# Four graph layers over a dense adjacency: the batch end reordered, two rows re-laid in memory and three more turned by VectorE

## The chip, the core and the metric

The kernel runs on one core of one Trainium2 chip. The metric is device microseconds of one execution. Before the change three runs gave 2345.05 us as median (2344.67 to 2345.7).

## The reference, cut to what matters

For each of 8 graphs there are 2048 nodes with 64 features and a dense 2048x2048 adjacency. Four layers follow one another, each with its residual and a layer norm:

```python
x = ln(x + L0(x, adj))   # Ws = 0.5*(adj + adj^T); K = Ws*sigmoid(U U^T); deg = K.sum(-1); d = rsqrt(deg)
                         # w_scale * (K * d[:,None] * d[None,:]) @ x
x = ln(x + L1(x, adj))   # three GCN layers, hidden 128: h = relu(adj @ (h W + b)), then h Wout + bout
x = ln(x + L2(x, adj))   # ((adj @ x) / colsum(adj)) @ Wn + x @ Ws + bias
x = ln(x + L3(x, adj))   # adj + I, scaled by rowsum^-0.5 on both sides, times x @ W, relu
```

All of it is in float32. L0 needs the adjacency and its transpose; L1 to L3 need the transpose as the moving operand of TensorE.

## The kernel before

**Tiles.** A graph's adjacency is 16 rows of blocks ("row I" below is 128 lines of 2048 numbers, 1 MB). `adjT` holds the whole transpose in on-chip memory: `adjT[:, j, I*128:(I+1)*128]` is block (I, j) transposed. Four slots (`rows`) and four `work` tiles of 1 MB each hold rows and intermediate tiles. The layers run after one another for a graph, and the kernel loops over the 8 graphs.

**Two ways to transpose a row.** (a) TensorE: `flip_row` (L441) transposes the 128x128 blocks of a row into PSUM, and ScalarE's `keep_row` (L715) copies them to `adjT`. (b) VectorE: the load itself (`load_turned`, L319, four DMAs, 128-byte pieces) swaps 32x32 blocks, and one VectorE transpose of 32x32 squares (`turn_row`, L934) finishes the row. From the second graph on, rows 0 to 3 (in the slots) and row 4 (in a work tile, `EXTRA`) take way (b), listed in `TURNED` (L62). Rows 5 to 15 take way (a), in the order `T_ORDER`: 5 to 11, then 15, 14, 13, 12. Of rows 5 to 7 the first 4 blocks and of rows 8 to 15 the first 8 blocks are left out (`LEFT`, L68); they are flipped later, during L0 (`flip_late`, L471; `LATE_AT` says after which tile), 19 units of 4 blocks.

**The end of a graph.** It is the place of the change. L3 is a product over four groups of 512 nodes (`narrow`, L486: 32 matrix instructions a group). `first_two` (L576) runs groups 0 and 1 interleaved in steps of four rows of features (`ys`), as these become ready; groups 2 and 3 follow. A row of the next graph may enter `adjT` only when the group that reads its columns is finished. VectorE waits for groups 0 and 1, turns rows 0, 1 and 2, then turns row 3 and row 4 inside the norms of groups 0 and 1 (L1156 to L1167). TensorE puts the flips of rows 5 to 8 between the products of group 3 (`FLIP_AFTER`, L84), and rows 9 to 11 and 15 to 12 behind them (L685). The small products `post_L3` (L664) feed VectorE's `sum_L3` (L1180), `variance` (L912) and `normalise` (L921); the power -0.5 in between is GpSimd's.

**The start of the next L0.** Tile i handles row J = 15-i: `add_row` forms row J plus transposed row J, columns 0 to 1023 on GpSimd (L1218) and 1024 to 2047 on VectorE (L932); TensorE forms logits, ScalarE the sigmoid, VectorE multiplies (`weigh`, L943). For tile 0 VectorE's part is split: columns 1024 to 1535 once row 11 is in `adjT`, then its first half is weighed, group 3 of the old graph is summed and normed, and only after all rows are in `adjT` come columns 1536 to 2047, tile 1 and the second half (`begin_first_tile`, L952 and L1221; `batch`, L975).

**Queues.** All DMAs are issued by SyncE in program order (L315 to L424). A load into a slot waits there until the slot's last row has been turned or flipped (L333 to L336), so the row loads of the next graph are issued one by one at the batch end. The loads of rows 1, 2, 0 wait for the end of the wide layers (the last two products of L1, L405), row 3 for L1's norm.

**The first graph** takes all rows by way (a). SyncE issues rows 0 to 4, then 21 small loads of weights and biases, then the features, then rows 5 to 15.

## Time and profile before

| | |
|---|---|
| median of three runs | 2345.05 us |
| the profiled execution | 2343.44 us, of which the span is 2341.7 us |
| TensorE / VectorE / ScalarE / GpSimd busy | 94% / 79% / 57% / 31% |
| one graph | some 288 us |
| granted clock, mean | 0.978 |

The page of the profile gives busy shares, the span in 40 slices, the chain of work that ended last, and the costliest groups. TensorE is busy nearly everywhere, so the shares say little; what counts is the chain, and the timelines of the engines over one batch end. All batch ends look alike; the one between the fourth and the fifth graph, at 1154 to 1210 us, is used.

### The profile page before, as it was taken

Reading aid. Unit: us, or ns where it says so; the run is one execution under the profiler, and the core shown is the slowest. Engines: PE = TensorE matmul, PEld = TensorE weight load, DVE = VectorE, ACT = ScalarE, POOL = GpSimd, SP = SyncE. Lnnn points to the kernel's source line nnn. Section 1 sums busy time; section 2 is a strip of 40 time slices with the busy share of each in tenths; the row PEclk is TensorE's granted clock in tenths of the full one; section 3 lists DMA queues with packets and bytes.
Section 4 is the critical chain, followed back from the end, with each engine's and each line's share of the span. In section 5 each row is a group of like instructions: output and inputs, shape, how many; then the busy total and the mean of one; then the engine's idle time right before and its main releaser. Section 6 shows DMA issues by size and latency. Waiting matters only on the chain.

```text
span 2341.7 us, 30686 instructions
## 1 busy us (share of the span) xinstructions
PE 2193.2 (94%) x10753; PEld 1254.2 (54%) x10800; DVE 1843.7 (79%) x3848; ACT 1336.0 (57%) x1692; POOL 732.2 (31%) x601
## 2 busy tenths in 40 slices
PE   6899988999889998899988999889998899988998
PEld 5358542584526844268452684527744277442763
DVE  2989669995799958999579995798857988589884
ACT  6677247771577715777067761667617675176750
POOL 1800338003370034700346003550036401374022
PEclk8999999999999999999999999999999999999999
DMA  7700465004650047400574005730157202571000
GB/s 271 223 1 1 73 220 180 1 1 81 227 165 1 1 82 247 145 1 1 91 256 127 1 7 115 250 101 1 19 119 258 78 1 33 119 267 37 1 1 10
DMA packets 391117, 223.13 MB, mean 95 GB/s; under 512 B 365878, under 2 KB 366772, under 8 KB 373940
## 3 DMA queue, kind: packets, MB, share of 16 engines
q1 hardware_dynamic: 390964, 221.16, 33.9%
q8 instruction: 88, 1.44, 0.2%
q14 instruction: 65, 0.53, 0.1%
HBM read 216.79 MB, written 4.19 MB: 94 GB/s over the span
## 4 chain that ended last, share of the span: by engine, by line
PE 69%; DVE 21%; DMA 4%; ACT 2%; issue 2%; POOL 1%; POOLq 0%; DVEq 0%
PE ps L489 26%; DVE work L949 10%; PE ps L501 10%; PE ps L503 9%; PE ps L502 9%; DVE work L932 5%; DMA rows<-in_adj 4%; PE ps L453 3%; PE ps L515 3%; PE ps L605 3%; PE ps L593 1%; PE ps L525 1%; DVE xa L925 1%; POOL rstd L1204 1%; PE ps L467 1%
## 5 line engine op out<-in xcount | busy, mean ns | idle before, releaser
L1078 DVE TENSOR_TENSOR adj_lo<-adjT,adj_hi 128x1024 fp32r<-128x1024 f32 x512 | 613.7, 1222 | 70.8 <-PE ps L503 37.4
L800 ACT ACTIVATE adj_hi<-adjT 128x1024 fp32r<-128x1024 f32 x512 | 540.9, 1060 | 171.4 <-PE ps L503 171.4
L1204 POOL TENSOR_TENSOR rstd<-var,neghalf 128x4 f32<-128x4 f32 (+1 forms) x136 | 139.8, 1028 | 1410.9 <-DVE var L919 1323.4
L501 PE MATMUL ps<-adj_hi,msg_hi 128*128 128x512 f32 x1024 | 408.9, 399 | 1.0
L503 PE MATMUL ps<-adj_hi,msg_lo 128*128 128x512 f32 x1024 | 399.2, 390 | 0.0
L502 PE MATMUL ps<-adj_lo,msg_hi 128*128 128x512 f32 x1024 | 398.8, 389 | 0.0
L1218 POOL TENSOR_TENSOR work<-rows,adjT 128x1024 f32<-128x1024 f32 x128 | 302.5, 2363 | 76.3 <-DMA rows<-in_adj 76.1
L774 ACT ACTIVATE work<-ps 128x512 f32<-128x512 f32 x96 | 57.2, 596 | 466.7 <-PE ps L489 403.1
L949 DVE SCALAR_TENSOR_TENSOR work<-ps,work 128x1024 f32<-128x1024 f32 x256 | 305.8, 1222 | 18.2 <-ACT ps L729 13.4
L729 ACT ACTIVATE ps<-ps 128x1024 f32<-128x1024 f32 x256 | 259.3, 1016 | 104.9 <-PE ps L467 104.8
L525 PE MATMUL ps<-work,xs 128*64 128x512 f32 x1024 | 258.5, 610 | 9.2 <-ACT xs L749 9.2
L489 PE MATMUL ps<-adjT,xo 128*64 128x512 f32 x1024 | 234.8, 615 | 19.5 <-DVE xo L1036 19.5
L489 PE MATMUL ps<-adjT,xa 128*64 128x512 f32 x1024 | 230.3, 597 | 1.4 <-DVE xa L925 1.4
L489 PE MATMUL ps<-adjT,work 128*64 128x512 f32 x1024 | 231.2, 597 | 0.0
L932 DVE TENSOR_TENSOR work<-rows,adjT 128x1024 f32<-128x1024 f32 (+1 forms) x136 | 170.3, 1257 | 68.8 <-ACT adjT L721 43.3
L501 PEld LDWEIGHTS ps<-adj_hi,msg_hi 128*128 128x128 f32 x1024 | 192.4, 188 | 45.7 <-issue 6.0
L503 PEld LDWEIGHTS ps<-adj_hi,msg_lo 128*128 128x128 f32 x1024 | 192.2, 188 | 40.7
L502 PEld LDWEIGHTS ps<-adj_lo,msg_hi 128*128 128x128 f32 x1024 | 192.6, 188 | 39.0 <-issue 1.9
L1204 POOL TENSOR_TENSOR dl<-deg,neghalf 128x1 f32<-128x1 f32 x128 | 174.3, 1361 | 77.8 <-DVE deg L987 77.2
L467 PE MATMUL ps<-umov,ustat 128*128 128x512 bf16 x465 | 147.9, 396 | 51.0 <-DVE work L949 38.4
L721 ACT ACTIVATE adjT<-ps 128x512 f32<-128x512 f32 (+2 forms) x186 | 118.0, 673 | 106.8 <-PE ps L453 106.3
L453 PE MATMUL ps<-ident,rows 128*128 128x128 f32 x864 | 130.5, 303 | 40.3 <-DMA rows<-in_adj 33.0
(97 smaller groups left out, 2392.1 us busy)
## 6 DMA issues: line engine op xcount, KB each, us to landing
rows<-in_adj SPq DMA_DIRECT2D x132, 1024.0 KB, 5.1
rows<-in_adj SPq DMA_DIRECT2D x112, 256.0 KB, 4.7
rows<-in_adj SPq DMA_DIRECT2D x24, 768.0 KB, 4.7
rows<-in_adj SPq DMA_DIRECT2D x32, 512.0 KB, 3.7
work<-in_adj SPq DMA_DIRECT2D x28, 256.0 KB, 4.6
xa<-in_x SPq DMA_DIRECT2D x32, 128.0 KB, 2.5
half_sums<-work SPq DMA_DIRECT2D x256, 0.5 KB, 2.1
out_x<-xb SPq DMA_DIRECT2D x32, 128.0 KB, 8.1
```

Of the source, the lines that this page charges most:

```text
L489: last = pe.matmul(ps[o * C:(o + 1) * C, bank, :], feats[:, k + o, :], adjT[:, k + o, g * GN:(g + 1) * GN], start=(k == 0), stop=(k + 2 == T))
L501: pe.matmul(ps[:, g, :], msg_hi[:, k, :], adj_hi[:, h, o, :], start=(k == 0), stop=False)
L502: pe.matmul(ps[:, g, :], msg_hi[:, k, :], adj_lo[:, l, o, :], start=False, stop=False)
L503: last = pe.matmul(ps[:, g, :], msg_lo[:, k, :], adj_hi[:, h, o, :], start=False, stop=(k + 1 == T))
L525: last = pe.matmul(ps[o * C:(o + 1) * C, half, :], xs[:, i % 2, :], work[:, WORK_OF[i % WORKS], g * GN:(g + 1) * GN], start=(i == 0), stop ...
L729: act.activation(ps[:, bank:bank + 2, :], ps[:, bank:bank + 2, :], ACT.Sigmoid).then_inc(sigmoid_done, 1)
L800: act.activation(adj_hi[:, n % HI_SLOTS, :, :], piece(n), ACT.Copy).then_inc(hi_ready, 1)
L932: return dve.tensor_add(work[:, WORK_OF[i % WORKS], lo:hi], rows[:, K_slot(J), lo:hi], adjT[:, J, lo:hi])
L949: dve.scalar_tensor_tensor(part, ps[:, bank:bank + 2, :].rearrange("p a n -> p (a n)"), 0.5, part, ALU.mult, ALU.mult, accum_out=kpart[:, ...
L1078: dve.tensor_sub(adj_lo[:, n % LO_SLOTS, :, :], piece(n), adj_hi[:, n % HI_SLOTS, :, :].bitcast(fp32)).then_inc(lo_ready, 1)
L1204: pool.tensor_tensor(dst, base, neghalf[:, 0:cols], ALU.pow).then_inc(done, 1)
L1218: pool.tensor_add(work[:, WORK_OF[i % WORKS], 0:POOL_COLS], rows[:, K_slot(J), 0:POOL_COLS], adjT[:, J, 0:POOL_COLS]).then_inc(pool_added, 1)
```

## The change

- Row 5 (`SPLIT`) is turned by VectorE too. It lies in two halves of 64 lines each, one in `xo` and one in the second half of `work[1]`; it is loaded together with row 3.
- Rows 6 and 7 (`RELAID`) are copied from memory to memory by `relay` with the 32x32 block swap, eight DMAs issued at the beginning of the wide layers. At the batch end an ordinary load brings blocks 4 to 15 of them into slots 0 and 1, and VectorE turns these. Their first 4 blocks stay late.
- `TURNED` has eight rows (0 to 3, 6, 7, 4, 5), TensorE flips rows 8 to 15. 18 late units in place of 19.
- The slots are assigned anew (`K_slot`, `T_slot`).
- L3's groups 0 and 1 are interleaved by `L3_ORDER`, in which group 0 ends earlier. VectorE turns rows 0 to 3 when group 0 is finished and rows 6 and 7 when group 1 is finished, ahead of the first `sum_L3`; row 4 and row 5 are turned inside the norms of groups 0 and 1.
- Flips: rows 8 and 9 behind group 2, rows 10 and 11 in group 3, rows 15 to 12 behind it. `post_L3` sits at other places, and ScalarE's order follows.
- Of rows 14, 13 and 12 only the right halves are loaded in turn; the left halves ("late left halves") are three DMAs behind row 12's, and the first readers wait for them (`left_loaded`).
- GpSimd's addition for tile 1 waits until the old graph's last group is normed.
- In the first graph rows 0 to 5 and the features are loaded first, then the other rows and left halves, and the 21 small loads last; the waits for them move behind L0. The setting of `xo`'s last column to 1 is done in every graph, on 16 numbers a partition.

```diff
-    TURNED = [*range(SLOTS), EXTRA]
+    SPLIT = SLOTS + 1
+    RELAID = [SPLIT + 1, SPLIT + 2]
+    TURNED = [*range(SLOTS), *RELAID, EXTRA, SPLIT]
-    LEFT = [0] * 5 + [G] * 3 + [2 * G] * 8
+    LEFT = [0] * 6 + [G] * 2 + [2 * G] * 8
-    LATE_AT = [(0, 0), (2, 3), (1, 2)] + [(1, 1)] * 4 + [(1, 0)] * 3 + [(0, 0)] * (T - 10)
+    LATE_AT = [(0, 0), (2, 3), (1, 2)] + [(1, 1)] * 4 + [(1, 0)] * 2 + [(0, 0)] * (T - 9)
-    L3_POST_AFTER = [(2, 4), (3, 0), (3, 8)]
-    FLIP_AFTER = {(3, 0): FIRST, (3, 4): FIRST + 1, (3, 8): FIRST + 2, (3, 12): FIRST + 3}
+    L3_ORDER = [(0, 0), (1, 0), (2, 0), (0, 1), (1, 1), (3, 0), (2, 1), (3, 1)]
+    L3_POST_AFTER = [(2, 2), (3, 2), (3, 10)]
+    FLIP_AFTER = {(2, 14): (8, 10), (3, 2): (10, 11), (3, 6): (11, 12)}
+    FIRST_BARE = 12
+        split_row = [xo[:, :, :].rearrange("p t c -> p (t c)"), work[:, 1, HALF:N]]
+        relaid = nc.dram_tensor("relaid", [len(RELAID), P, N], fp32, kind="Internal").ap()
...
+            def relay(b):
+                if b > 1:
+                    sp.wait_ge(row_turned, (b - 1) * len(TURNED))
+                for i, I in enumerate(RELAID):
+                    load_turned(b, I, relaid[i], relaid_ready)
             def load_T(b, I):
+                source = rows_of(b, I)
+                if b and I in RELAID:
+                    sp.wait_ge(relaid_ready, b * len(RELAID) * Q_DMAS * DMA)
+                    source = relaid[RELAID.index(I)]
...
-                at = 0 if I >= T - SLOTS else LEFT[I] * P
-                sp.dma_start(rows[:, T_slot(I), at:N], rows_of(b, I)[:, at:N]).then_inc(row_loaded[T_slot(I)], DMA)
+                at = 0 if I == T - 1 else LEFT[I] * P
+                sp.dma_start(rows[:, T_slot(I), at:N], source[:, at:N]).then_inc(row_loaded[T_slot(I)], DMA)
+            def load_lefts(b):
+                for I in range(T - 2, T - SLOTS - 1, -1):
+                    sp.dma_start(rows[:, T_slot(I), 0:LEFT[I] * P], rows_of(b, I)[:, 0:LEFT[I] * P])\
+                        .then_inc(left_loaded[I - (T - SLOTS)], DMA)
...
                 if not last:
+                    relay(b + 1)
                     sp.wait_ge(tile_used, b * 2 * TILES + 2 * TILES)
                     for I in (1, 2, 0):
                         load_T(b + 1, I)
                     sp.wait_ge(x_ready, b * X_ALL + X_L2)
                     load_T(b + 1, SLOTS - 1)
+                    load_split(b + 1)
...
-                    for I in T_ORDER[FIRST:NT]:
+                    for I in T_ORDER[SPLIT + 1:NT]:
                         load_T(b + 1, I)
+                    load_lefts(b + 1)
...
+                for q, g in L3_ORDER:
+                    pe.wait_ge(ys_ready, b * NG + (q + 1))
+                    for k in range(q * G, (q + 1) * G, 2):
+                        last = narrow(g, g, ys, k)
...
-                dve.transpose(adjT[:, :, I * P:(I + 1) * P],
-                              T_row(I).rearrange("p (j n) -> p j n", n=P)).then_inc(row_turned, 1)
+                dve.transpose(adjT[:, LEFT[I]:T, I * P:(I + 1) * P],
+                              T_row(I)[:, LEFT[I] * P:N].rearrange("p (j n) -> p j n", n=P)).then_inc(row_turned, 1)
...
                 dve.wait_ge(adjT_ready, b * N1 + 2 * NT)
+                dve.memset(xo[:, :, C - 1:C], 1.0)
                 add_columns(0, (T - SLOTS) * P, N).then_inc(dve_added, 1)
...
                 if not is_last:
+                    dve.wait_ge(acc_done, b * ACC_ALL + (ACC_L3 + 1))
+                    for I in range(SLOTS):
+                        turn_row(b + 1, I)
                     dve.wait_ge(acc_done, b * ACC_ALL + (ACC_L3 + 2))
-                    for I in TURNED[0:3]:
+                    for I in RELAID:
                         turn_row(b + 1, I)
...
-                        turn_row(b + 1, TURNED[3 + g])
+                        turn_row(b + 1, (EXTRA, SPLIT)[g])
...
                 pool.wait_ge(adjT_ready, b * N1 + 2 * (NT - SLOTS + 1))
+                if b:
+                    pool.wait_ge(x_ready, b * X_ALL)
                 add_row(b, 1)
```

## Rows read from the trace of the kernel before

**Rows 1.** The page, part 1: busy time, share of the span, instructions.
```profile
PE 2193.2 (94%) x10753; PEld 1254.2 (54%) x10800; DVE 1843.7 (79%) x3848; ACT 1336.0 (57%) x1692; POOL 732.2 (31%) x601
```

**Rows 2.** Chain of waits, whole span: start, length, what; first and last of seven.
```profile
328.68 8.34 DMA rows<-in_adj
...
2056.27 8.28 DMA rows<-in_adj
```

**Rows 3.** Timeline of TensorE, one batch end: start, length, line, tiles, count [idle before].
```profile
1154.56 13.47 PE L489 MATMUL ps<-adjT,work 128*64 128x512 f32 x62
...
1169.00 5.37 PE L489 MATMUL ps<-adjT,work 128*64 128x512 f32 x24
1174.30 1.53 PE L453 MATMUL ps<-ident,rows 128*128 128x128 f32 x12
1175.66 1.00 PE L515 MATMUL ps<-wks,work 128*128 128x64 f32 x8
...
1188.43 1.09 PE L453 MATMUL ps<-ident,rows 128*128 128x128 f32 x8
```

**Rows 4.** Timeline of ScalarE there: the last copy into adjT.
```profile
1203.30 0.60 ACT L721 ACTIVATE adjT<-ps 128x512 f32<-128x512 f32 x1 [0.26 <-PE ps L453]
```

**Rows 5.** Timeline of VectorE over the same batch end.
```profile
1165.56 6.70 DVE L940 STREAM_TRANSPOSE adjT<-rows 128x2048 f32<-128x2048 f32 x3 [6.50 <-issue]
1172.18 0.39 DVE L1182 TENSOR_TENSOR work<-ps,dinv 128x256 f32<-128x256 f32 x1
...
1174.19 2.30 DVE L940 STREAM_TRANSPOSE adjT<-rows 128x2048 f32<-128x2048 f32 x1
1176.42 0.94 DVE L925 TENSOR_SCALAR xb<-work,moments,rstd 128x64 f32<-128x64 f32 x4
...
1193.53 1.90 DVE L932 TENSOR_TENSOR work<-rows,adjT 128x512 f32<-128x512 f32 x1 [5.01 <-ACT adjT L721]
...
1199.75 3.00 DVE L925 TENSOR_SCALAR xb<-work,moments,rstd 128x64 f32<-128x64 f32 x4 [1.13 <-POOL rstd L1204]
1204.00 1.83 DVE L932 TENSOR_TENSOR work<-rows,adjT 128x512 f32<-128x512 f32 x2 [1.24 <-ACT adjT L721]
1206.13 1.22 DVE L949 SCALAR_TENSOR_TENSOR work<-ps,work 128x1024 f32<-128x1024 f32 x1 [0.31 <-ACT ps L729]
```

**Rows 6.** Timeline of GpSimd there: the additions of tiles 0 and 1.
```profile
1192.53 2.35 POOL L1218 TENSOR_TENSOR work<-rows,adjT 128x1024 f32<-128x1024 f32 x1 [5.03 <-DMA rows<-in_adj]
...
1199.69 2.35 POOL L1218 TENSOR_TENSOR work<-rows,adjT 128x1024 f32<-128x1024 f32 x1
```

**Rows 7.** Timeline of SyncE's DMA queue: issue start, time in issue, line, count.
```profile
1003.72 21.37 SPq L401 DMA_DIRECT2D half_sums<-work  x32
1114.31 24.19 SPq L323 DMA_DIRECT2D rows<-in_adj  x16
...
1167.90 25.17 SPq L338 DMA_DIRECT2D rows<-in_adj  x11
```

**Rows 8.** DMA issues by size: count, KB each, median us to landing.
```profile
rows<-in_adj SPq DMA_DIRECT2D x24, 768.0 KB, 4.7
rows<-in_adj SPq DMA_DIRECT2D x32, 512.0 KB, 3.7
...
out_x<-xb SPq DMA_DIRECT2D x32, 128.0 KB, 8.1
```

**Rows 9.** Windows: length, each engine busy, granted clock, DMA share, GB/s; the turned loads.
```profile
1126.00:1141.00 15.00, 14.83 (x82) 6.58 (x78) 2.04 (x6) 2.86 (x5) 7.28 (x11) 1.00 1.11 174
```

**Rows 10.** The start of the first graph: timelines of TensorE, SyncE's queue and VectorE.
```profile
25.00 1.94 PE L453 MATMUL ps<-ident,work 128*128 128x128 f32 x16 [0.33 <-ACT adjT L721]
27.27 3.47 PE L453 MATMUL ps<-ident,rows 128*128 128x128 f32 x24 [0.33 <-ACT adjT L721]
...
48.98 1.97 PE L453 MATMUL ps<-ident,rows 128*128 128x128 f32 x8 [0.48 <-DMA rows<-in_adj]
...
20.18 18.57 SPq L338 DMA_DIRECT2D rows<-in_adj  x11
...
53.88 1.22 DVE L949 SCALAR_TENSOR_TENSOR work<-ps,work 128x1024 f32<-128x1024 f32 x1 [0.44 <-ACT ps L729]
```

More of the change, by code:

```diff
@@ L179, in adjacency_stack_kernel @@
         extra_loaded = sem("extra_loaded")
+        split_loaded = sem("split_loaded")
+        relaid_ready = sem("relaid_ready")
         row_turned = sem("row_turned")
+        left_loaded = [sem(f"left_loaded{i}") for i in range(SLOTS - 1)]
         x_loaded = sem("x_loaded")
@@ L287, in T_slot, with T_block @@
                 return K_slot(I)
-            return I if I < EXTRA else (I - 1) % SLOTS
+            return I if I < EXTRA else (I - 2) % SLOTS
         def T_row(I):
             return work[:, WORK_OF[0], :] if I == EXTRA else rows[:, T_slot(I), :]
-        T_uses = [[I for I in T_ORDER if I != EXTRA and T_slot(I) == s] for s in range(SLOTS)]
+        def T_block(I, j):
+            if I == SPLIT:
+                return split_row[j // (T // 2)][:, j % (T // 2) * P:(j % (T // 2) + 1) * P]
+            return T_row(I)[:, j * P:(j + 1) * P]
+        T_uses = [[I for I in T_ORDER if I not in (EXTRA, SPLIT) and T_slot(I) == s] for s in range(SLOTS)]
         K_uses = [[J for J in range(T - SLOTS - 1, -1, -1) if K_slot(J) == s] for s in range(SLOTS)]
@@ L346, in load_extra, with load_split @@
                     sp.dma_start(T_row(EXTRA), rows_of(b, EXTRA)).then_inc(extra_loaded, DMA)
+            def load_split(b):
+                for h in range(2):
+                    if b:
+                        load_turned(b, SPLIT, split_row[h], split_loaded, 2 * h, 2)
+                    else:
+                        sp.dma_start(split_row[h], rows_of(b, SPLIT)[:, h * HALF:(h + 1) * HALF]).then_inc(split_loaded, DMA)
             def load_K(b, J):
@@ L363, in _ @@
             load_extra(0)
+            load_split(0)
+            for g in range(NG):
+                sp.dma_start(xa[:, g * G:(g + 1) * G, :],
+                             nodes_of(x, 0)[:, g * G:(g + 1) * G, :]).then_inc(x_loaded, DMA)
+            for I in T_ORDER[SPLIT + 1:NT]:
+                load_T(0, I)
+            load_lefts(0)
             sp.wait_ge(wss_cleared, 1)
@@ L383, in _ @@
             sp.dma_start(mask[:, :, :], nodemask).then_inc(const_loaded, DMA)
-            for g in range(NG):
-                sp.dma_start(xa[:, g * G:(g + 1) * G, :],
-                             nodes_of(x, 0)[:, g * G:(g + 1) * G, :]).then_inc(x_loaded, DMA)
-            for I in T_ORDER[FIRST:NT]:
-                load_T(0, I)
             def batch(b, last):
@@ L474, in flip_late @@
                 pe.wait_ge(row_loaded[K_slot(I)], K_loaded(b, I))
+                if T - SLOTS <= I < T - 1:
+                    pe.wait_ge(left_loaded[I - (T - SLOTS)], DMA * (b + 1))
                 if u >= 2:
@@ L609, in batch @@
                 first_three()
+                if b == 0:
+                    pe.wait_ge(const_loaded, CONSTS * DMA)
+                    pe.wait_ge(w0_ready, 1)
                 for k in range(0, T, 2):
@@ L678, in batch @@
                         if (g, k) in FLIP_AFTER and not is_last:
-                            flip_row(b + 1, FLIP_AFTER[g, k])
+                            for n in range(*FLIP_AFTER[g, k]):
+                                flip_row(b + 1, n)
                         if (g, k) in L3_POST_AFTER:
@@ L851, in batch @@
                 for g in range(NG):
+                    if not is_last:
+                        for n in ((), (), range(FIRST, SLOTS * 2), range(SLOTS * 2, FIRST_BARE))[g]:
+                            keep_row(b + 1, n)
+                        if g == NG - 1:
+                            sigmoid(b + 1, 0, 0)
                     if g >= 2:
@@ L897, in _ @@
             restart()
-            dve.memset(xo[:, :, :], 1.0).then_inc(xo_set, 1)
-            dve.wait_ge(const_loaded, CONSTS * DMA)
-            dve.tensor_sub(w0s[:, :], w0s[:, :], w0last[:, :]).then_inc(w0_ready, 1)
-            dve.wait_ge(xo_set, 1)
             def over(stat):
@@ L934, in turn_row @@
             def turn_row(b, I):
+                if I == SPLIT:
+                    dve.wait_ge(split_loaded, split_there(b))
+                    for h in range(2):
+                        at = I * P + h * (P // 2)
+                        last = dve.transpose(adjT[:, :, at:at + P // 2], split_row[h].rearrange("p (j n) -> p j n", j=T))
+                    last.then_inc(row_turned, 1)
+                    return
                 if I == EXTRA:
@@ L1210, in add_row @@
                 pool.wait_ge(row_loaded[K_slot(J)], K_loaded(b, J))
+                if T - SLOTS <= J < T - 1:
+                    pool.wait_ge(left_loaded[J - (T - SLOTS)], DMA * (b + 1))
                 if i == T - 2 * G:
```

43 lines of the change are left out of this document (24 added, 19 removed).

## The prediction

> **What bounds the kernel now.** The page first: TensorE is busy for 94% of the span [rows 1], so the busy shares point at nothing. The chain of waits comes next. It runs on TensorE and VectorE nearly everywhere, but at each of the seven batch ends it holds one piece of 8 to 9 us that is no engine's work: a row of the next graph on its way in [rows 2]. Then the timelines over one batch end. TensorE works through L3 at 62 instructions in 13.47 us, 0.217 us each [rows 3]; groups 0 and 1 are finished at 1165.5 us, where VectorE starts its first turn [rows 5]. SyncE issues the last eleven rows from 1167.9 to 1193.1 us, one as each slot comes free [rows 7], and the last three are full rows, 3 MB within the last few microseconds. ScalarE puts the last block into adjT at 1203.9 us [rows 4], VectorE adds columns until 1205.8 us and weighs the second half of tile 0 at 1206.13 us [rows 5]. I call that start "the handover": behind it L0 runs in its own rhythm, which the change leaves alone. So the change is worth seven times what the handover moves, and once what the start moves.
>
> **TensorE's path.** Three flips of 12 blocks go (rows 5 to 7, 1.5 us each [rows 3], 4.4 us), and of the late units one of 19, which lies beside VectorE's work. By the new order, from 1165.5 us on: 8 instructions 1.8, post_L3 0.9 (1.00 by its row, with overlap), 24 instructions 5.3, to 1173.5 us. Flips of rows 8 and 9 at 1.05 each (1.09 for 8 blocks), 8 instructions, flip, post, 8, flip, 8, post: the third post_L3 is through at 1185.0 us. Then 0.4 for the logits, 8 instructions, a flip and the last post_L3 to 1189.2 us, three flips at 1.4 (the pace of ScalarE's copies) and the last copy 0.6: adjT is whole at 1194 us, against 1203.9 [rows 3, 4].
>
> Is each row there in time? In the new order 16 instructions of group 1 stand behind the end of group 0, so group 0 is finished 16 x 0.217 = 3.5 us ahead of 1165.5, at 1162.0. VectorE's turns cost 6.70 / 3 = 2.23 us each [rows 5]. Row 6 may be loaded when row 0 is turned, at 1164.3, and takes 4.7 us to landing [rows 8]: 1169.0. Row 7 lands at 1171.2. Rows 8 and 9 wait for rows 2 and 3 to be turned (1168.7, 1170.9) and land after 3.7 us at 1172.4 and 1174.6, where TensorE wants them at 1173.5 and 1174.6. Rows 10 and 11 wait for the turns of 6 and 7 and land at 1176.4 and 1178, wanted at 1177.4 and 1181. Row 12, now half a row, is issued at about 1182.6 and lands at 1186.3, and is wanted after 1191. So the 8 us of the chain go entirely, and VectorE is late next.
>
> **VectorE's path.** It gets 2.5 more rows' worth of turning, all of it on its own path. Step by step: four turns from 1162.0, 8.9 us, 1170.9. Rows 6 and 7 at three quarters of a row, 1.7 each (row 7 landed 1171.2, no wait): 1174.3. First sum and variance 2.0 (1172.18 to 1174.19 [rows 5]), turn of row 4 2.25, norm 0.95: 1179.5, where post_L3(1) is just ready (1179.4). Sum 2.0, row 5 in two halves 2.3, norm 0.95: 1184.8. The third sum waits for post_L3 until 1185.0 and ends at 1187.2; 1.13 for GpSimd's power [rows 5]; the norm starts at 1188.4.
>
> Here is a cost that the row at 1199.75 shows. A norm step alone takes 0.94 us; that one took 3.00, and the GpSimd addition of 1199.69 to 1202.04 lies right over it; VectorE went on only when it had ended [rows 5, 6]. In the old order row 15 was late, so the addition of tile 0 fell into VectorE's idle time. Now row 15 is there from 1180 us and all turns are done, so GpSimd starts that addition the moment its power is out, at 1188.4, on top of the third norm: 3.0 in place of 0.95, to 1191.4. Then 0.6 for 512 columns (1.83 for 1536 [rows 5]), 1.2 for weighing, 2.1 for the fourth sum, 1.1 for the power, and 1.0 for the fourth norm, which the new wait of GpSimd keeps clear: 1197.4. Only now GpSimd's addition for tile 1 may start, and at the same moment VectorE wants its 1536 columns (the setting of 16 numbers ahead of them is below 0.1). They exclude each other: 2.35 + 1.83, rounded 4.3 with what lies between. Handover at 1201.8 against 1206.13: **4.3 us less, seven times, 30.1 us**. The new wait of GpSimd has its powers and the addition of tile 2 queued behind it, which wait for VectorE's first degree in any case.
>
> Where the cost is unknown: the turning of 12 blocks and of half rows isn't in the trace. Bounds for each are a proportional part of 2.23 (1.7 and 1.1) and a whole turn of 2.3 [rows 5]; I take the proportional ones. With whole turns 3.5 us more come, and the handover gains 0.8.
>
> **The relay.** No transfer from memory to memory is in the trace. It is eight DMAs of 256 KB in 128-byte pieces, issued when the queue's half_sums are out at 1025 us [rows 7], and the next DMA, row 1, is wanted at 1114. The bounds: turned loads with the same pieces run at 174 GB/s [rows 9], so 2.1 MB take 12 us; the stores to memory took 8.1 us for 128 KB, 16 GB/s [rows 8], so 131 us. The row of the turned loads is nearest, since size and layout of the pieces are the same; I take 12 to 40 us, hidden in the 89 us of the wide layers in which the queue moves nothing. Behind it four rows (24.19 us of issue for 16 DMAs [rows 7]) become five, some 30 us to 1145, and row 0 is wanted at 1162: it costs nothing up to 1162 - 1025 - 30 = 107 us. The engines' own ports show no loss under turned loads either: TensorE is busy for 14.83 of 15 us [rows 9].
>
> By the Trainium skill (DMA: Bandwidth & Descriptors, Specifications) pieces below 512 bytes are read, modified and written, which would make the relay's writes slower than its reads; no row here shows a write to memory in 128-byte pieces.
>
> **Left halves.** Three DMAs of 512 KB go behind row 12, issued by 1184, at rows' rates landed by 1195; the first reader is the addition of tile 1 at 1197.4. Nothing. In L0 the loads are gated by slots as before. The 0.1 us of the memset is inside the rounding.
>
> **The start.** SyncE began rows 5 to 15 at 20.18 us, behind the small loads; TensorE then waited for rows to the end and adjT was whole at 48.98 + 1.97 + 0.6 = 51.6 us [rows 10]. Now slots alone gate them. ScalarE paces the flips: 2.27 us a full row (25.00 to 27.27). Row 5 from 27.27 to 29.5; rows 6 and 7 at 1.8 (1.53 and the 0.33 of waiting for the copy); eight rows at 1.4 (1.09 and 0.33); the last copy 0.6: 45.0 us. That is 6.6 less, of which the additions of GpSimd and VectorE for tile 1, one after the other again, take up to 1.3, as the left half of row 14 is there only at 44. I take **5.5 us**. If rows arrive at the old pace all of it is gone; if the additions don't collide it is 6.6.
>
> **Sum.** 30.1 + 5.5 = 35.6 us from the profiled execution's 2343.44: 2307.8. The median of the runs is 1.6 above that execution, so 2309 us.
>
> **Rivals.**
> (A) *GpSimd and VectorE meet less.* At 1197.4 both become ready in the same 0.1 us; if VectorE's two additions go first, or the addition of tile 0 misses the third norm, 2.35 us less at each end: 16.5 us, 2293. For it: the waits are equal. Against: the addition of 1192.53 began ahead of VectorE's at 1193.53 and held it back [rows 5, 6]; and two VectorE additions leave a gap between them. By the Trainium skill (SBUF — State Buffer, Who interferes with whom) whichever starts first holds the shared ports for its whole instruction; the trace agrees, with 3.00 us for 0.94.
> (B) *The loads of rows 8 and 9 come late.* They have no slack. With 5.1 in place of 3.7 us (three loads now stand within 7 us) TensorE slips by 1.4, post_L3(1) and (2) with it, and VectorE, which waits for both: 10 us of the 30 go, 2319. For it: in the last rows landing took over 8 us [rows 2]. Against: that was with 3 MB queued.
> (C) *Slower: the relay takes over 107 us.* At the stores' 16 GB/s, 131 us, rows 1, 2, 0, 3 and 5 come 24 us late at each end, less the 4.3 gained: 7 x 20 = 138 us slower, some 2480. It decides from 20 GB/s down. For it only the store's row, and that 8.1 us holds a wait in the queue behind row loads; against it rows 9.
> (D) *Nothing gained.* VectorE's turns cost whole turns and the loads are late too: 0.8 left of 4.3, less 1.4: 2340 to 2348.
>
> **Chances and range.** The forecast (2301 to 2315) 0.50, A 0.22, B 0.18, C 0.04, D 0.06. The range reaches to A and past B, with the start at either bound: 2287 to 2324. What a measurement of this kernel can tell from no change is about 0.2%, 4.7 us. Faster: forecast, A, B: 0.90; within: 0.06; slower: 0.04.
>
> **What would show it.** Right: no 8 us DMA piece at the batch ends; the last copy into adjT near 9 to 10 us earlier against L3's end; a VectorE norm of some 3 us under GpSimd's addition of tile 0; VectorE's additions stretched to over 4 us next to GpSimd's tile 1; a graph of some 284 us; a first weighing of the second half at about 48 us; the relay ended before 1114 us. Wrong: idle time of TensorE ahead of the flips of rows 8 and 9 (B); a turned load issued late, or waits of VectorE for rows 0 to 3 (C); partial turns as long as whole ones (D); no stretched addition at the handover (A).

## The result, and the profile after

The changed kernel takes 2330.64 us (median of six runs, 2329.22 to 2335.87); the kernel before took 2344.86 (six runs, 2341.71 to 2347.43). The ratio is 0.9942 with a 95% interval of 0.9931 to 0.9953: 0.6% faster, by 14 us where 36 were forecast, and outside the range of 2287 to 2324. The profiled execution took 2329.95 us with a span of 2328.2; the one before 2343.44 and 2341.7.

To see where the time went, the span is cut at points that both traces have. "L3" runs from the start of its first product to that of its last, "handover" is as in the prediction (VectorE weighs the second half of tile 0), "tile 4" is the weighing of tile 4's first half, "L1 first" the stretch from L1's first product to the wide layers. All columns but the first come from the profiled execution, in us. The last five are means over the seven graphs from the first handover to the eighth, so "handover to tile 4" holds the first graph's handover and not the last graph's (e1 to e12 are experiments, below):

| kernel | median of runs | first handover | handover to tile 4 | L1 first | L3 | last product to handover | graph |
|---|---|---|---|---|---|---|---|
| before | 2344.86 | 53.88 | 14.54 | 34.98 | 37.99 | 18.13 | 287.94 |
| changed | 2330.64 | 52.44 | 15.49 | 35.22 | 38.53 | 14.64 | 286.11 |
| e1 | 2326.85 | 52.14 | 15.38 | 35.37 | 37.79 | 14.64 | 285.44 |
| e2 | 2320.47 | 51.59 | 14.53 | 33.83 | 39.13 | 14.65 | 284.38 |
| e3 | 2327.94 | 53.18 | 15.51 | 34.97 | 38.61 | 13.45 | 284.81 |
| e4 | 2335.95 | 51.61 | 15.78 | 35.04 | 39.66 | 14.50 | 287.24 |
| e5 | 2331.97 | 51.78 | 15.60 | 34.21 | 39.44 | 14.66 | 286.13 |
| e6 | 2338.18 | 51.60 | 15.57 | 35.04 | 39.71 | 14.64 | 287.20 |
| e7 | 2338.59 | 56.14 | 15.65 | 35.27 | 38.52 | 14.64 | 286.29 |
| e8 | 2290.85 | 52.63 | 14.76 | 34.07 | 37.39 | 12.60 | 281.04 |
| e9 | 2287.11 | 51.93 | 14.15 | 34.50 | 37.41 | 12.01 | 280.32 |
| e10 | 2286.83 | 51.57 | 13.72 | 35.04 | 36.15 | 12.67 | 279.83 |
| e11 | 2280.65 | 52.12 | 13.74 | 34.80 | 36.19 | 12.10 | 279.14 |
| e12 | 2333.59 | 51.82 | 15.33 | 35.04 | 39.12 | 14.64 | 286.36 |

The stages left out (all of L0 from tile 4 on, the wide layers, L2) are the same in all of them within 0.1 us. Seven graphs gained 1.83 us each, 12.8; the first handover came 1.4 earlier; behind the last handover 0.7 was lost: 13.5, which is the difference of the spans. The handover stage alone gained 3.49 x 7 = 24.4 us. Of that L3 took back 0.54 x 7 = 3.8, the stretch behind the handover 0.95 x 7 = 6.6, and L1's first stretch 1.7 (its length changes without any edit near it, see e2).

The page's part 1 for the changed kernel; the row before is [rows 1]:

```profile
PE 2155.7 (93%) x10473; PEld 1214.9 (52%) x10520; DVE 1885.6 (81%) x3883; ACT 1300.1 (56%) x1642; POOL 735.7 (32%) x601
```

Work has gone from TensorE to VectorE, but TensorE shed 37.5 us of busy time and the span only 13.5: the rest is idle time. The chain of waits names it (start, length, what; the start of the first graph and the batch end between the fourth and fifth graph):

```profile
35.23 7.68 DMA rows<-in_adj
...
1163.96 5.68 DMA rows<-in_adj
```

The pieces of 8.3 to 8.8 us of [rows 2] are gone, but each of the seven ends now holds one of 4.1 to 5.7 us. It is row 9. TensorE over that batch end (start, length, line, tiles, count, idle before and releaser), as [rows 3] of before:

```profile
1166.35 1.09 PE L501 MATMUL ps<-ident,rows 128*128 128x128 f32 x8
1169.69 1.09 PE L501 MATMUL ps<-ident,rows 128*128 128x128 f32 x8 [2.25 <-DMA rows<-in_adj]
...
1189.20 0.81 PE L515 MATMUL ps<-umov,ustat 128*128 128x512 bf16 x3 [0.97 <-ACT adjT L780]
1189.85 1.04 PE L532 MATMUL ps<-ident,rows 128*128 128x128 f32 x8
1197.94 1.03 PE L515 MATMUL ps<-umov,ustat 128*128 128x512 bf16 x2 [7.05 <-DVE work L1014]
```

Two idle stretches: 2.25 us ahead of row 9's flip inside L3 (1.35, 1.75, 1.67, 2.25, 0.66, 1.12, 1.33 at the seven ends, mean 1.45), and 7.05 us ahead of the second logits of tile 1, for which TensorE has nothing left but to wait for VectorE. VectorE meanwhile, as [rows 5]:

```profile
1155.04 12.21 DVE L1005 STREAM_TRANSPOSE adjT<-rows 128x2048 f32<-128x2048 f32 x6 [3.20 <-issue]
...
1174.62 0.42 DVE L1253 TENSOR_TENSOR work<-ps,dinv 128x256 f32<-128x256 f32 x1 [2.26 <-PE ps L565]
...
1183.68 3.01 DVE L983 TENSOR_SCALAR xb<-work,moments,rstd 128x64 f32<-128x64 f32 x4 [1.12 <-POOL rstd L1275]
...
1192.79 0.67 DVE L990 TENSOR_TENSOR work<-rows,adjT 128x512 f32<-128x512 f32 x1
...
1193.37 3.36 DVE L990 TENSOR_TENSOR work<-rows,adjT 128x1024 f32<-128x1024 f32 x1
1196.66 1.21 DVE L1014 SCALAR_TENSOR_TENSOR work<-ps,work 128x1024 f32<-128x1024 f32 x1
...
1203.94 1.22 DVE L1014 SCALAR_TENSOR_TENSOR work<-ps,work 128x1024 f32<-128x1024 f32 x1 [1.28 <-ACT ps L788]
```

And GpSimd's two additions, as [rows 6]:

```profile
1183.62 2.36 POOL L1291 TENSOR_TENSOR work<-rows,adjT 128x1024 f32<-128x1024 f32 x1
...
1192.86 2.79 POOL L1291 TENSOR_TENSOR work<-rows,adjT 128x1024 f32<-128x1024 f32 x1 [1.15 <-DVE xb L983]
```

The reader sees the norm of 3.01 us under the addition of tile 0, and VectorE's addition of 3.36 us under that of tile 1 (1.22 alone). The second sum waits 2.26 us for `post_L3`, which is row 9's wait handed on. The weighing of tile 0's second half starts at 1196.66: the handover.

The relay in SyncE's queue (start, time in issue), and its landing on the page beside that of other row loads (count, KB each, median us to landing); [rows 7, 8] before:

```profile
1017.22 12.46 SPq L339 DMA_DIRECT2D relaid<-in_adj  x8
1107.08 24.37 SPq L339 DMA_DIRECT2D rows<-in_adj  x16
```

```profile
rows<-in_adj SPq DMA_DIRECT2D x80, 512.0 KB, 5.7
rows<-in_adj SPq DMA_DIRECT2D x112, 256.0 KB, 4.6
relaid<-in_adj SPq DMA_DIRECT2D x56, 256.0 KB, 5.1
rows<-relaid SPq DMA_DIRECT2D x14, 768.0 KB, 4.3
```

The relay is issued in 12.5 us, and the issue ends 77 us ahead of the next load. The 512 KB loads are 80 now, the half rows among them, and take 5.7 us at the median; the 32 of before took 3.7.

### The profile page after: what moved, and what is told of

It reads as the page before. It is cut to its first block, busy times and chain, and to the rows that moved or that the text cites. A ratio compares the mean times of both kernels' runs of the same rounds, so it can differ in the third digit from the quotient of the medians.

```text
span 2328.2 us, 30232 instructions
## 1 busy us (share of the span) xinstructions
PE 2155.7 (93%) x10473; PEld 1214.9 (52%) x10520; DVE 1885.6 (81%) x3883; ACT 1300.1 (56%) x1642; POOL 735.7 (32%) x601
## 4 chain that ended last, share of the span: by engine, by line
PE 60%; DVE 26%; issue 6%; POOL 3%; ACT 2%; DMA 2%; POOLq 0%; DVEq 0%
PE ps L539 20%; DVE work L1014 11%; PE ps L551 10%; PE ps L553 10%; PE ps L552 10%; DVE work L990 6%; DVE adjT L1005 3%; PE ps L655 3%; PE ps L565 2%; POOL rstd L1275 2%; DMA rows<-in_adj 2%; PE ps L643 1%; PE ps L575 1%; DVE xa L983 1%; PE ps L501 1%
## 5 line engine op out<-in xcount | busy, mean ns | idle before, releaser
L539 PEld LDWEIGHTS ps<-adjT,xo 128*64 128x64 f32 x1024 | 74.0, 142 | 169.8 <-issue 145.6
L841 ACT ACTIVATE adj_hi<-adjT 128x2048 fp32r<-128x2048 f32 x80 | 152.8, 1910 | 2.3
```

Source lines behind the costliest of these rows:

```text
L539: last = pe.matmul(ps[o * C:(o + 1) * C, bank, :], feats[:, k + o, :], adjT[:, k + o, g * GN:(g + 1) * GN], start=(k == 0), stop=(k + 2 == T))
```

## The experiments

Diffs are against the changed kernel (`-` its line), unless said otherwise.

**e1: is L3's loss the early flip of row 9?** Row 9 is flipped eight products later.

```diff
-    FLIP_AFTER = {(2, 14): (8, 10), (3, 2): (10, 11), (3, 6): (11, 12)}
+    FLIP_AFTER = {(2, 14): (8, 9), (3, 2): (9, 11), (3, 6): (11, 12)}
```

> The changed kernel with the flip of row 9 moved behind the next 8 product instructions, next to row 10's; nothing else. Theory 1 (row 9's load lands 1 to 2.6 us late at each of the seven batch ends and VectorE waits for the post_L3 behind it): TensorE's 2.25 us idle piece ahead of row 9 goes, the stretch from L3's first product to the handover falls from 53.2 to some 51.5 us, 1.7 us at each end, total 2330.6 - 12 = 2319. Rival (VectorE is bound by its own turns and collisions, the wait is hidden): the stretch stays at 53.2 +- 0.3 and the total within 3 us of 2330.6.

Measured: 2326.85 us, ratio 0.9920 [0.9904, 0.9937]. L3 fell from 38.53 to 37.79. TensorE there:

```profile
1167.97 1.09 PE L501 MATMUL ps<-ident,rows 128*128 128x128 f32 x8 [0.44 <-DMA rows<-in_adj]
1169.54 1.09 PE L501 MATMUL ps<-ident,rows 128*128 128x128 f32 x8 [0.47 <-DMA rows<-in_adj]
```

The kernel gained 4 us where 12 were expected. Of the 1.45 us of waiting 0.57 is left on the mean of the seven ends: row 9 still waits, and now row 10 behind it. L3 got shorter by 0.74 and the stage behind it stayed at 14.64, so the wait does come from the landing and does move the handover; a full cure must give both rows room.

**e2: is the time behind the handover that of an idle TensorE?** The three late units that fell behind the second logits of tile 1 are put ahead of them, where TensorE idles.

```diff
-    LATE_AT = [(0, 0), (2, 3), (1, 2)] + [(1, 1)] * 4 + [(1, 0)] * 2 + [(0, 0)] * (T - 9)
+    LATE_AT = [(0, 0), (5, 0), (1, 2)] + [(1, 1)] * 4 + [(1, 0)] * 2 + [(0, 0)] * (T - 9)
```

> The changed kernel with all five late units of tile 1 ahead of its second logits (LATE_AT[1] = (5, 0) for (2, 3)), so that TensorE does them in its 7 us of idleness before the handover and not behind it. Theory 1 (handover to tile 4 got longer by 0.95 us, 14.5 to 15.5, because this work now meets a TensorE that idled and runs at 1.2 GHz): that stretch falls below 14.5 us, total 2330.6 - 7 to -12 = 2319 to 2324. Rival (the stretch is bound by ScalarE's and VectorE's own order, the clock matters little): it stays within 0.3 us of 15.5 and the total within 3 us.

Measured: 2320.47 us, ratio 0.9894 [0.9879, 0.9909], 10 us less than the changed kernel. TensorE before the handover:

```profile
1186.57 1.12 PE L532 MATMUL ps<-ident,rows 128*128 128x128 f32 x8 [1.31 <-ACT adjT L794]
1187.98 0.63 PE L532 MATMUL ps<-ident,rows 128*128 128x128 f32 x4 [0.29 <-ACT adjT L794]
1192.34 1.04 PE L515 MATMUL ps<-umov,ustat 128*128 128x512 bf16 x2 [3.73 <-DVE work L1014]
```

The single gap of 7.05 us became 1.31, 0.29 and 3.73, and the stretch to tile 4 fell to 14.53, the value of before. L3 rose to 39.13 at the same time. L1's first stretch took 33.59 us in six of the eight graphs, where the changed kernel had that in two: in most graphs of all kernels it takes either 33.59 or 35.28, and goes with the clock of its first half (granted 1.00 and 0.90 in the changed kernel's first and second graph). What decides between them I did not find; it is worth 1.7 us a graph and moves the totals by several us without any edit there. So the 10 us are not e2's edit alone: over the seven graphs the stretch to tile 4 brought 6.7, L1's stretch 9.7, and L3 took 4.2.

**e3: does VectorE have to wait for GpSimd's power ahead of the fourth norm?** The last group's sum and variance come ahead of tile 0's first part.

```diff
+                    sum_L3(b, g, result, seen, grp)
+                    variance(yv[g % 2])
                     if g == NG - 1 and not is_last:
                         begin_first_tile(b + 1)
-                    sum_L3(b, g, result, seen, grp)
-                    variance(yv[g % 2])
```

> The changed kernel with the fourth sum and variance of L3 on VectorE ahead of the first part of tile 0, so that GpSimd's power for it (1.13 us of VectorE idleness) runs beside the 512 columns and the weighing. Theory 1 (VectorE's own chain is the bound of the batch end): the stretch from L3's last product to the handover falls from 14.65 to some 13.5 us, total 2330.6 - 8 = 2322.6. Rival (TensorE or ScalarE bind there): 14.65 stays, total within 3 us of 2330.6.

Measured: 2327.94 us, ratio 0.9925 [0.9910, 0.9940]; the stage to the handover is 13.45, 1.2 less, as expected, so VectorE's own chain does bind there. Over the seven graphs that and the rest gave 9.1 us; in the same execution the first handover came 0.7 later and the part behind the last handover took 3.2 more, in the two stretches that go with the clock.

**e4: is GpSimd's new wait worth its place?**

```diff
-                if b:
-                    pool.wait_ge(x_ready, b * X_ALL)
```

> The changed kernel without the new wait of GpSimd's addition of tile 1 for the last norm. Theory 1 (each of the two collisions costs the one who comes second GpSimd's whole 2.35 us): the fourth norm takes 3.0 in place of 0.98 us, the additions behind it 1.9 in place of 3.9 us, the handover moves by 0.3 us at most and the total stays within 3 us of 2330.6. Rival (the new wait is what costs the gain: without it GpSimd's addition falls into the idle 1.13 us ahead of the norm): handover 1 to 2 us earlier, total 2316 to 2323.

Measured: 2335.95 us, ratio 0.9962 [0.9949, 0.9975]. VectorE, under GpSimd's addition of 1195.21 to 1197.55:

```profile
1195.21 2.34 POOL L1291 TENSOR_TENSOR work<-rows,adjT 128x1024 f32<-128x1024 f32 x1
...
1195.27 3.00 DVE L983 TENSOR_SCALAR xb<-work,moments,rstd 128x64 f32<-128x64 f32 x4 [1.13 <-POOL rstd L1275]
1198.33 0.67 DVE L990 TENSOR_TENSOR work<-rows,adjT 128x512 f32<-128x512 f32 x1
...
1198.92 1.22 DVE L990 TENSOR_TENSOR work<-rows,adjT 128x1024 f32<-128x1024 f32 x1
```

The collision is only exchanged: the norm takes 3.00 in place of 0.98, the addition 1.22 in place of 3.36, and the stage 14.50 in place of 14.64. The wait is worth nothing at this place. The total was to stay within 3 us and rose by 5. In the profiled execution, which was 10 us longer than the changed kernel's, L3 took 39.66 us, 7.9 more over the seven graphs, with 2.1 us of waiting for row 9 on average; e6 comes back to this.

**e5: the clock or the order?** 44 transposes of the identity into PSUM fill TensorE's gap; nothing reads them.

```diff
+                    if i == 1:
+                        for _ in range(44):
+                            pe.transpose(ps[:, 0, 0:P], ident[:, :], ident[:, :])
```

> The changed kernel; the late units stay where they are, and TensorE does 44 idle transposes of the identity (some 5.6 us, into a PSUM bank that nothing reads then) ahead of tile 1's second logits, within its 7 us of idleness before the handover. Theory 1 (the stretch from the handover to tile 4 grew by 0.95 us because TensorE stands still ahead of it and then runs at 1.2 GHz): with the engine busy the clock stays at 2.4 GHz and the stretch falls from 15.5 to 14.5 us without any work being moved, total 2318 to 2324. Rival (in the run with the late units moved it was the moved work that shortened the stretch): 15.5 stays, total within 3 us of 2330.6.

Measured: 2331.97 us, ratio 0.9949 [0.9934, 0.9964], within 3 us of the changed kernel, as the rival gave it. The stages say more: there are two kinds of batch end. Windows behind the handover at the end of the first graph and at that of the second: length, busy time of each engine, granted clock, DMA share, GB/s:

```profile
346.00:356.00 10.00, 9.95 (x57) 4.85 (x58) 8.89 (x14) 8.62 (x14) 8.79 (x6) 1.00 0.81 299
...
628.00:638.00 10.00, 8.99 (x39) 4.60 (x37) 6.53 (x12) 6.59 (x12) 8.13 (x5) 0.66 0.63 214
```

With the clock at 1.00 the stretch to tile 4 takes 14.33 to 14.52 us (five ends), with 0.66 it takes 17.0 (two ends), for the same instructions and with the late units where they were: 15.12 on the mean of the seven ends, against 15.57 in the changed kernel. At those two ends the clock fell some 2.5 us behind the handover although the filler had run; why there and not at the other five stays open. In the first graph the filler only stood in the way: it ran from 51.77 to 56.74 us, behind the handover of 51.78, and that stretch took 17.85 us (14.35 without it) at a clock of 1.00. This and an L3 of 39.44 took more back than the five ends gained, and a shorter stretch of L1 (34.21) evened it out.

The changed kernel shows the same by itself. At its eight handovers, by the granted clock of the 10 us behind each, the stretch takes 14.35 us at 1.00, 14.77 and 14.95 at 0.80, 15.57 to 15.87 at 0.67 to 0.70, and 16.20 at 0.64. In the kernel before the clock is 0.84 to 1.00 there and the stretch 14.34 to 14.79. Now the changed kernel around its handover at 1196.66, and the kernel before around its own at 1206.13 (same columns):

```profile
1195.00:1199.00 4.00, 1.06 (x4) 0.59 (x5) 3.96 (x5) 0.00 (x0) 1.45 (x3) 0.59 0.57 236
1199.00:1202.00 3.00, 2.78 (x13) 2.28 (x12) 2.18 (x6) 2.30 (x4) 2.49 (x2) 0.50 0.27 41
1202.00:1205.00 3.00, 3.00 (x16) 1.24 (x14) 1.72 (x2) 2.80 (x4) 3.00 (x2) 0.91 0.88 347
```

```profile
1200.00:1206.00 6.00, 4.40 (x17) 2.98 (x17) 4.58 (x6) 3.34 (x6) 2.04 (x1) 0.50 0.42 103
1206.00:1209.00 3.00, 3.00 (x14) 2.25 (x13) 2.58 (x5) 2.56 (x5) 1.30 (x2) 0.50 0.23 33
1209.00:1212.00 3.00, 2.29 (x18) 1.69 (x16) 2.43 (x4) 2.68 (x6) 2.48 (x2) 0.99 0.85 350
```

Both have some us at half clock (1.2 GHz), but before they end 3 us behind the handover, after between 5 and 6 us behind it. In the kernel before, the clock fell 7.3 us ahead of this handover, among TensorE's waits for the last rows; in the changed kernel it fell 0.9 us ahead of it, inside the gap of 7 us, and so at every end (0.4 to 3.7 us ahead). TensorE's instructions behind the handover are the same ones in the same order; in the changed kernel the late units take

```profile
1198.76 1.91 PE L532 MATMUL ps<-ident,rows 128*128 128x128 f32 x8
1200.90 1.09 PE L532 MATMUL ps<-ident,rows 128*128 128x128 f32 x4 [0.22 <-ACT adjT L794]
1201.78 0.99 PE L515 MATMUL ps<-umov,ustat 128*128 128x512 bf16 x2
```

and in the kernel before

```profile
1208.25 1.43 PE L482 MATMUL ps<-ident,rows 128*128 128x128 f32 x8
1210.39 0.63 PE L482 MATMUL ps<-ident,rows 128*128 128x128 f32 x4 [0.70 <-ACT adjT L735]
1210.85 0.59 PE L467 MATMUL ps<-umov,ustat 128*128 128x512 bf16 x2
```

The sigmoid behind them is late and VectorE waits 1.28 us for it. So the 0.95 us is the clock. e2 gets it back by taking the slow work out of the way (its clock still falls, to 0.66 to 0.83 over the 10 us behind a batch end's handover), and e5 at the ends where the clock stays up.

**e6: what does the relay cost, or bring?** Rows 6 and 7 are loaded plainly from the adjacency and nothing is relayed, so these blocks of the adjacency are not transposed rightly and the output differs.

```diff
-                if b and I in RELAID:
-                    sp.wait_ge(relaid_ready, b * len(RELAID) * Q_DMAS * DMA)
-                    source = relaid[RELAID.index(I)]
...
-                    relay(b + 1)
```

> The changed kernel without the copies from memory to memory: rows 6 and 7 are loaded straight from the adjacency, without the 32x32 swap, so blocks of these two rows are wrong in the output. Theory 1 (the relay is hidden in the wide layers): all stretches stay, total within 2 us of 2330.6. Rival (its 14.7 MB or the reading from the copied rows delay the loads behind them): L3's stretch, 38.5 us, gets shorter by 0.5 us or more through an earlier row 9, total 2320 to 2327.

Measured: 2338.18 us, ratio 0.9973 [0.9964, 0.9982]: 7.5 us slower without the relay. Its TensorE:

```profile
1172.23 1.09 PE L497 MATMUL ps<-ident,rows 128*128 128x128 f32 x8 [2.29 <-DMA rows<-in_adj]
```

Row 9's wait is 1.9 to 2.5 us at every end (mean 2.2), and L3 39.71, where either no change or a shorter L3 was expected. No stage got shorter by leaving the relay out, so the relay costs nothing that shows. That the copy lands sooner than the adjacency would be too much to read from it: e4 and e12 have the relay and no edit near L3, and there the wait is 2.1 and 2.0 us. In the kernels that flip row 9 at this place it lies between 1.4 and 2.2, worth 5 us in all, and it goes with the landing of row 9: 4.9 us on average in the changed kernel and in e7, with waits of 1.45 and 1.4, and 5.6 in e4 and e6, with waits of 2.1 and 2.2. What sets the landing within these bounds stays open. So a difference of 5 us between two of these kernels says nothing by itself; the stages do.

**e7: what are the left halves worth?** Rows 14 to 12 are loaded whole, as before.

```diff
-                at = 0 if I == T - 1 else LEFT[I] * P
+                at = 0 if I >= T - SLOTS else LEFT[I] * P
```

> The changed kernel with rows 14, 13 and 12 loaded whole in turn, no late left halves. Theory 1 (VectorE is the bound behind L3, adjT is whole 3 to 4 us before VectorE wants it): up to 3 us of cover, so the batch ends get at most 1 us longer each, total 2330 to 2338; the first graph, which has no VectorE chain, gets 3 to 4 us longer. Rival (the rows are the bound as before the change): each end 4 us longer, total 2355 to 2362.

Measured: 2338.59 us, ratio 0.9971 [0.9961, 0.9980]. The first handover is at 56.14 in place of 52.44; the seven ends are as they were (L3 38.52, handover 14.64). Their gain is 3.7 us at the start and nothing at the ends. The total is 8 us longer; the other 4 lie in the two stretches that go with the clock, 3.1 of them behind the last handover, and are not the edit's.

**e12: the small loads.** The 21 small loads go back ahead of the features.

> The changed kernel with the 21 small loads at their old place, between rows 0 to 5 and the features. Theory 1 (in the first graph slots gate rows 6 to 9, and the small loads' 12.5 us of issuing lie beside that, rows 6 and later being wanted from 30 us on): the first handover moves by 1 us at most from 52.4, total within 2 us of 2330.6. Rival (moving them away is what gave the start's 1.4 us): first handover at 54 to 56 us, total 2332 to 2335.

Measured: 2333.59 us, ratio 0.9955 [0.9941, 0.9969], first handover 51.82 against 52.44; the 3 us more in all lie elsewhere (L3 39.12). So the move of the small loads brings nothing; the rows of the first graph wait for something else (below).

**e8 to e11: towards a faster kernel.** e8 takes e2 and e3 together, spreads the flips (one row at each place), and has VectorE form tile 0's 1536 columns, with GpSimd's tile 1 behind them:

```diff
-    FLIP_AFTER = {(2, 14): (8, 10), (3, 2): (10, 11), (3, 6): (11, 12)}
+    FLIP_AFTER = {(2, 14): (8, 9), (3, 2): (9, 10), (3, 6): (10, 11), (3, 12): (11, 12)}
...
-                add_columns(0, POOL_COLS, (T - SLOTS) * P)
+                add_columns(0, 0, (T - SLOTS) * P).then_inc(pool_added, 1)
...
-                if b:
-                    pool.wait_ge(x_ready, b * X_ALL)
+                pool.wait_ge(pool_added, b * T + 1)
```

> Towards a faster version: flips of rows 9, 10, 11 one place later each, the five late units first, the fourth sum ahead of tile 0, and tile 0's 1536 columns all on VectorE (1.9 us), GpSimd's addition of tile 1 starting right behind them beside the weighing. Theory 1 (VectorE's chain with its two collisions is the bound): from L3's last product to the handover 14.65 falls by 1.2 (sum first) and some 1.9 (no collision under the third norm, the additions 1.9 in place of 3.9, a part of it back under the fourth norm) to 11.5 us; L3's stretch 38.5 to 37.3; to tile 4 15.5 to 14.5: 5.2 us at each end, 36 us, and the first graph as it is: 2292 to 2298. Rival (TensorE and ScalarE, whose last copy is 5.9 us behind L3's last product start, become the bound first): no gain below 13 us for the stretch, total 2302 to 2310.

Measured: 2290.85 us, ratio 0.9773 [0.9757, 0.9789]. L3 is 37.39: with one flip at each place TensorE waits only 0.1 us on average for the loads of the rows flipped there, which confirms e1's reading. The handover stage is 12.60, a us more than hoped, since the fourth norm now meets tile 1:

```profile
1171.85 1.76 DVE L990 TENSOR_TENSOR work<-rows,adjT 128x1536 f32<-128x1536 f32 x1
...
1171.99 2.48 POOL L1275 TENSOR_TENSOR rstd<-var,neghalf 128x4 f32<-128x4 f32 x1 [4.17 <-DVE var L977]
1174.44 2.34 POOL L1291 TENSOR_TENSOR work<-rows,adjT 128x1024 f32<-128x1024 f32 x1
...
1174.79 2.72 DVE L983 TENSOR_SCALAR xb<-work,moments,rstd 128x64 f32<-128x64 f32 x4
```

VectorE does 1536 columns in 1.76 us, while GpSimd's 1024 had cost it 2.07 us of a norm. The holding up goes both ways: GpSimd's power, 1.01 us alone, takes 2.48 beside VectorE's addition. Of the 35.5 us that the seven graphs gained on the changed kernel, 14.3 lie in the handover stage, 8.0 in L3, 5.1 in the stretch to tile 4, and 8.0 in L1's first stretch, which the edit does not touch. e9 is e8 with only 512 columns of tile 1 on GpSimd.

> The kernel of the last run (tile 0 on VectorE) with 512 of tile 1's columns on GpSimd in place of 1024, the other 1536 on VectorE. Theory 1 (GpSimd's 2.34 us addition holds the fourth norm up by 1.75 us): halved, it ends beside the weighing; the norm takes 1.0, the additions 0.6 longer: last product to handover 12.6 to 11.5 us, total 2290.9 - 8 = 2283. Rival (TensorE's last post_L3 or ScalarE's last copy, at 7.3 us behind the last product, bind by then): 12.4 or more, total above 2288.

Measured: 2287.11 us, ratio 0.9752 [0.9738, 0.9767]; handover stage 12.01, half of the gain expected. e10 is e8 with row 11's flip behind L3 (`FIRST_BARE = 11`), so that the last `post_L3` is earlier.

> The kernel with tile 0 on VectorE, its row 11 flipped behind group 3's last product (FIRST_BARE = 11, no flip at (3, 12)), so that the last post_L3 stands 1 us earlier. Theory 1 (VectorE waits 0.93 us for that post_L3 before its fourth sum): L3's stretch 37.4 to 36.4 and the rest unchanged at 12.6, or 0.9 less in sum: 2290.9 - 6 = 2285. Rival (row 11 or the last copies then come late for the 1536 columns or for the handover): the sum of both stretches within 0.3 us of 50.0, total within 2 us of 2290.9.

Measured: 2286.83 us, ratio 0.9751 [0.9736, 0.9765]: L3 36.15 and the stage to tile 4 13.72. e11 is both, and in the first graph row 15's left half is loaded behind the other rows.

> Both edits of the two runs before, and in the first graph only the right half of row 15 in turn, its left half first among the late ones. Theory 1: 14 us from the two edits, and the first handover 1.5 to 3 us earlier, since row 15's load (7.7 us, 1 MB) is what TensorE and ScalarE wait for there: 2274 to 2276. Rival (the first graph is bound by the bytes, the left half is wanted just as soon for tile 0): first handover at 52 us as before, total 2276 to 2279.

Measured: 2280.65 us (2280.34 to 2281.81), ratio 0.9726 [0.9711, 0.9740], the fastest here: 64 us below the kernel before, 50 below the changed one, and 5 to 7 above what was expected, part of it for the start. GpSimd's half addition of tile 1 and VectorE ahead of the handover:

```profile
1165.20 1.26 POOL L1302 TENSOR_TENSOR work<-rows,adjT 128x512 f32<-128x512 f32 x1
...
1165.55 1.64 DVE L989 TENSOR_SCALAR xb<-work,moments,rstd 128x64 f32<-128x64 f32 x4
...
1167.83 1.75 DVE L996 TENSOR_TENSOR work<-rows,adjT 128x1536 f32<-128x1536 f32 x1
```

The first handover did not move (52.12): with row 15 out of the way VectorE waits for its left half until 46.72 us and then has 5.4 us of its own to do.

## Why the prediction missed, step by step

**TensorE's path: right in its parts, wrong in the loads.** Products, flips and the pace of ScalarE's copies are as put. Row 9 is not in time. The step "land after 3.7 us at 1172.4 and 1174.6" is the term that was mis-sized: row 9's load took 5.68 us at the batch end shown and 4.09 to 5.68 at the seven, 4.9 on average. Row 8's took 4.40 here and was in time. 3.7 was the median of 32 loads of the kernel before, rows 8 to 11 [rows 8]. At the batch end shown they were issued at 1176.5, 1176.9, 1180.0 and 1183.4 us, the last two over 3 us behind the load ahead of them, and landed after 3.5, 4.4, 3.4 and 3.4 us. In the new order rows 6 to 9 follow one another every 2.2 us (1157.43 to 1163.96), and rows 10, 11 and 15 are issued 1.7 to 3.7 us behind row 9. The loads of the kernel before that came every 2.2 us, of 768 KB, took 4.5, 5.4 and 5.9 us at this batch end; that was the rhythm to price by. The DMA engines are well filled there (columns as above):

```profile
1160.00:1164.00 4.00, 4.00 (x24) 2.03 (x24) 4.00 (x3) 0.00 (x0) 0.00 (x0) 1.00 0.88 318
1164.00:1170.00 6.00, 3.75 (x23) 1.74 (x20) 5.86 (x14) 1.60 (x3) 0.64 (x1) 1.00 0.85 239
```

In the kernel before their share was 0.49 between 1180 and 1188 us, where two of the loads of 3.4 us fall. That the denser traffic makes the landing longer is read from this and tried by no run; the bytes ahead do not fix it, since at one end of e7 the same four loads in the same rhythm had row 9 landed after 4.12 us, and TensorE did not wait. The text itself said that these loads have no slack. This was rival B, with its 1.4 us (1.45 measured); e1 shows that the handover follows the wait, and e8, where the wait is 0.1 us, that it can be cured. B's price of 10 us for it was right (1.45 x 7), but B alone gives 2319 us; the rest of the miss is in the steps below.

**VectorE's path: right in its own steps.** Six turns were forecast at 12.3 us and took 12.21, so partial turns cost their part (half turns 1.24 and 1.20). The norm of 3.0 is there as 3.01, the two additions of 4.3 as 4.0 (0.67 + 3.36). From group 0's end to the handover 39.8 us were forecast; it took 41.6 (1155.04 to 1196.66). The difference is row 9's wait, 2.3 us here, less 0.4 in the additions. The new wait of GpSimd "keeps clear" the fourth norm at the price of the addition behind it; e4 shows that the two are equal, 14.50 against 14.64 us of stage, which the forecast didn't say.

**"Behind it L0 runs in its own rhythm, which the change leaves alone": failed.** The stretch from the handover to tile 4 lost 0.95 us on average, 6.6 us in all. Putting adjT whole 10 us earlier while VectorE gains 4 opens a gap of 7 us in TensorE; the forecast worked out both ends of it (1194 and 1201.8) and gave it no price. No rival held this. e2, e5's two kinds of batch end, the eight handovers of the changed kernel and the windows show it.

**The relay: right.** From its first issue at 1017.22 to its last landing it took 15.7 us (15.2 to 16.8 over the graphs) against a forecast of 12 to 40, all hidden, and C falls. By the Trainium skill (DMA: Bandwidth & Descriptors, Specifications) pieces below 512 bytes are read, modified and written, and miss the full rate. Little of this shows in the copy beside the turned loads, whose pieces are as small: 256 KB land in 5.1 us in memory and in 4.6 on the chip.

**Left halves: right at the ends** (e7: nothing).

**The start: 1.4 us came and 5.5 were forecast.** TensorE there:

```profile
33.84 4.05 PE L501 MATMUL ps<-ident,rows 128*128 128x128 f32 x24 [0.20 <-ACT adjT L780]
39.25 1.09 PE L501 MATMUL ps<-ident,rows 128*128 128x128 f32 x8 [1.36 <-DMA rows<-in_adj]
42.95 7.05 PE L501 MATMUL ps<-ident,rows 128*128 128x128 f32 x32 [2.62 <-DMA rows<-in_adj]
```

Up to 38 us it runs at the pace put (the flips of rows 8 to 10 end at 37.9; forecast 37.3). Then it waits 1.36 us for row 11 and 2.62 us for row 15, whose full 1 MB takes 7.68 us in the chain above, and flips the last four rows at 1.76 us each, where 1.4 stood; the granted clock is 0.50 from 42 to 48 us. adjT is whole at 50.6 in place of 45.0. "Now slots alone gate them" is the step that failed: landing gates them too. That the small loads stood in the way was also wrong (e12). The left halves are worth 3.7 us (e7), more than the whole gain of 1.4, so something else in the new start costs; what, stays open. With row 15's left half moved (e11) the last logits come 3.2 us earlier and nothing is gained, since VectorE's additions then decide, which wait for it.

**The sum.** By the parts: the ends brought 20.6 us up to the handover (3.49 less 0.54, seven times) where 30.1 stood, 10 of it lost to row 9; 6.6 behind the handover and 1.7 in L1's first stretch were not foreseen, nor 0.7 behind the last handover; the start brought 1.4 for 5.5. Of these the 1.7 and the 0.7 are chance as far as is known: L1's two lengths come without any edit. The direction held, and so did what the change does to VectorE. The landing of row 9, the stretch behind the handover and the gating of the start were wrong, and the chance of 0.18 for B alone was too low for a step without slack.

## What to carry to other kernels

A load that must land just in time is priced by loads that were issued as densely, not by the median landing of its size elsewhere; where the forecast says "no slack", that case is the likeliest, not a rival. Judge a small edit by the stages that it touches: here totals differ by some 5 us for other reasons. When a change makes two engines arrive at different times, the gap between them is itself a term: see which clock it leaves behind and what work is queued past it. Where two engines exclude each other, a wait only chooses which instruction pays; move the columns to the faster engine (e8, e9), or put the work where neither waits.
